# A four-layer hybrid block on one core: expert rows signalled in two parts, buffer fills moved, first loads split, another order at the end of the middle stage

## The chip, the cores and the metric

The kernel runs on one NeuronCore of a Trainium2 chip. Its engines are TensorE (PE, matrix products; PEld is its weight loading), VectorE (DVE), ScalarE (ACT), GpSimd (POOL) and SyncE (SP, which here only issues transfers). Each runs its own instructions in order, and semaphores tie them together. Sixteen DMA engines move data for all of them. The metric is the device time of one execution in microseconds (us). The kernel before has a median of 667.14 us over three runs (664.51 to 667.46).

## The reference, cut to what matters

The input is 16 batches of 256 tokens of width 128. Four layers follow one another, each on the layer-normed result of the last and added to it:

```
x = x + attention_a(norm(x))     # one head, width 128, softmax over 256 keys
x = x + experts(norm(x))
x = x + attention_b(norm(x))     # 16 heads of width 8, causal softmax
x = x + experts(norm(x))         # the same weights again
```

The expert layer routes each of the 4096 tokens to its two best of 8 experts:

```
probs = softmax(x @ gate_w.T + gate_b);  topk_prob, topk_idx = top_k(probs, 2)
for c in range(2):                                  # first choice, then second
    pos   = running count of tokens per expert      # a token beyond CAP = 320 is dropped
    xbuf[idx * CAP + pos] = x                       # unused slots hold zero
    hmid  = relu(xbuf @ W1[e] + b1[e]);  yb = hmid @ W2[e] + b2[e]
    y    += yb[slot of the token] * prob            # for the tokens that were kept
```

## The kernel before, in words

Everything is float32 but the scores of the second attention. The program has four stages. The order of work on each engine is written out: in strings of step names for the two attentions, in code for the experts.

**First stage** (first attention and routing of the first expert layer). The batches go in 8 pairs. The strings `PE_OF_A`, `ACT_OF_A` and `DVE_OF_A` say in which order a unit's steps stand on PE, ACT and DVE, with an offset to the pair. Routing a pair ends in `sidx`, the slot numbers of its 512 tokens and two choices (steps `r_count` and `r_slots` on DVE). POOL then issues 8 indirect transfers per pair (`scatter`, L892), each of which writes 128 rows of `xr` into the slot buffers `xbuf[0][c]` in DRAM. `xr` has room for three pairs, so ACT's normalisation of pair j into `xr` (L732) first waits until the 8 scatters of pair j − 3 have landed (`scat`). SP stores each batch's result to `acc[0]` (L539, 16 stores), in the order in which the batches are done.

**Expert layer** (function `experts`, k = 0 for the first, 1 for the second). 8 experts, each with 2 x 320 slots, seen as 5 row tiles of 128: tiles 0 and 1 hold first choices, 3 and 4 second choices, tile 2 half of each. SP loads an expert's slots with four transfers (L556; `pieces_of_slots` yields the two of choice 0, then the two of choice 1) after all scatters have landed. PE turns the 5 tiles (`tokens`), multiplies by W1 (`hidden`, shared out between ACT and DVE for the relu), and multiplies by W2: 5 tiles x 4 products into two banks of PSUM, with one signal `f_y` at the end. On PE the hidden product of the next expert stands ahead of the second product of this one. DVE adds the bias, multiplies by the routing weights (`weigh`, L1162 to L1166) and signals `f_ye`. POOL then issues 5 indirect transfers per expert (`add`, L907), one per row tile, that add the 128 rows onto the tokens' rows in DRAM. A token may stand among first choices of one expert and second choices of another, so an add waits for the landing of earlier adds that could touch the same row: the first two of an expert for all earlier adds counted in `added_early`, the third (tile 2) for those in `added_late`.

The slot buffers `xbuf[1]` of the second layer and the spare rows behind the output must hold zeros (and harmless row numbers) before that layer's scatters. SP fills them during the first expert layer, behind the loads of expert 4 (L567 to L571): two transfers of 1.31 MB and one of 0.64 MB. The like fill for the first layer is issued by POOL in the first stage.

**Middle stage** (second attention, and routing of the second expert layer). SP brings X back from `acc[0]` once all adds have landed. Queries and keys are split into three bfloat16 parts, stored to `qk_parts` in DRAM, and loaded as stacks `qs` (three transfers) and `ks` (one), half of the heads at a time. Batch 0's first stack is special: ACT issues its keys (step `first_stack`), SP its queries. The first scores of batch 0 wait for all four transfers. Strings `ON_PE`, `ON_ACT`, ... give each engine's order within a unit. After the last batch, `END_OF_C` gives one order of steps that every engine follows: the last batch's attention output (`pv_old`, `t_tile0`, `t_tile1`, `t_turn`, `t_out`) and the routing of the last pair in two parts, `a` for batch 14 and `b` for batch 15. POOL's last 8 scatters follow: four wait for the indices of part a, four for those of part b.

**Second expert layer**: as the first, adding onto the output.

## Time and profile before

The profiled execution took 662.01 us, its span from the first to the last instruction 660.2 us.

| stretch of the span, us | what runs | PE busy | DVE | ACT | POOL | granted TensorE clock |
|---|---|---|---|---|---|---|
| 0 to 124 | first stage | 81.1 | 81.7 | 75.5 | 70.9 | 0.86 |
| 124 to 234 | first expert layer | 81.3 | 31.9 | 18.8 | 62.0 | 0.87 |
| 234 to 555.5 | middle stage | 276.4 | 245.3 | 219.4 | 123.1 | 0.92 |
| 555.5 to 660.2 | second expert layer | 80.7 | 31.8 | 18.8 | 62.0 | 0.89 |

Busy time is in us of the stretch. No engine is busy all the time in any stretch, so shares alone do not say what the end waits for. The chain of waits does: it follows the last instruction back to what released it, and in this profile it changes between engines from stage to stage. A POOL instruction that issues a transfer counts as busy only while it writes the transfer's descriptors (0.97 us for a scatter, 1.55 for an add); the pause of 0.30 between two of them belongs to the issuing.

### The profile page before, as it was taken

How to read it: one execution, taken by the hardware profiler on the slowest of the kernel's cores; microseconds unless marked ns; L12 is line 12 of the kernel's file. 1: busy time of each engine (PE TensorE's matmuls, PEld its weight loads, DVE VectorE, ACT ScalarE, POOL GpSimd, SP SyncE). 2: the span in 40 equal slices, each digit the busy share in tenths (PEclk: the TensorE clock that was granted, in tenths of full speed). 3: DMA queues.
4: the chain of work that ended last, by engine and by line, in shares of the span. 5: the costliest groups of instructions: out<-in, count | busy, mean ns of one | idle time of the engine just before them, and what ended most of it. 6: DMA issues, size and time to landing. Idle time of an engine off the chain costs nothing.

```text
span 660.2 us, 14432 instructions
## 1 busy us (share of the span) xinstructions
PE 519.5 (79%) x4794; PEld 405.7 (61%) x4794; DVE 390.7 (59%) x2302; ACT 332.5 (50%) x743; POOL 317.9 (48%) x401
## 2 busy tenths in 40 slices
PE   5999940199998034899999999999999940999980
PEld 4898830178787021667777777777777630678870
DVE  4799872024432126779888888888988541243331
ACT  5999840022220031578788787878776730222210
POOL 2237777304788800223362727272714144058787
PEclk9999965599998655899999999999999975899996
DMA  3893220228853424334353534343433011236433
GB/s 103 184 307 93 66 69 19 63 58 183 179 72 37 35 56 137 98 110 125 106 152 100 152 109 140 106 141 98 128 96 102 5 57 48 73 66 101 69 37 36
DMA packets 68309, 64.62 MB, mean 98 GB/s; under 512 B 8776, under 2 KB 57537, under 8 KB 68236
## 3 DMA queue, kind: packets, MB, share of 16 engines
q1 hardware_dynamic: 51816, 49.85, 26.1%
q0 software_dynamic: 16336, 13.55, 13.2%
q8 instruction: 39, 0.64, 0.4%
q10 hardware_dynamic: 84, 0.29, 0.2%
q14 instruction: 34, 0.28, 0.1%
HBM read 35.87 MB, written 30.99 MB: 101 GB/s over the span
## 4 chain that ended last, share of the span: by engine, by line
PE 46%; issue 14%; POOL 13%; DVE 10%; DMA 9%; ACT 4%; SPq 2%; POOLq 0%; DVEq 0%; ACTq 0%
PE PS L1269 41%; POOL xbuf L892 8%; PE PS L1266 5%; DMA qs<-qk_parts 3%; DVE junk L1234 2%; DMA qk_parts<-parts 2%; DMA acc<-ye,nums 2%; POOL out L907 2%; SPq L604 1%; DMA xbuf<-xr,sidx 1%; ACT px L833 1%; POOL acc L907 1%; DMA xe<-xbuf 1%; ACT xr L671 1%; POOL res L937 1%
## 5 line engine op out<-in xcount | busy, mean ns | idle before, releaser
L892 POOL DMA_INDIRECT xbuf<-xr,sidx x128 | 125.4, 980 | 98.0 <-DVE sidx L1072 64.1
L1234 DVE CUSTOM_DVE_ANT_0 junk<-PS,causal 128x128 bf16<-128x128 f32 (+1 forms) x512 | 152.8, 353 | 29.4 <-PE PS L1269 26.9
L833 ACT ACTIVATE px<-PS 128x768 f32<-128x768 f32 x128 | 101.8, 803 | 11.9 <-PE PS L1269 11.0
L1269 PE MATMUL PS<-qs,ks 75*128 75x256 bf16 (+1 forms) x512 | 96.8, 248 | 1.0 <-DMA qs<-mpT 0.6
L1269 PE MATMUL PS<-ks,qs 72*128 72x128 bf16 (+1 forms) x512 | 84.6, 255 | 7.2 <-DVE mx L1234 4.3
L907 POOL DMA_INDIRECT acc<-ye,nums x40 | 61.9, 1549 | 47.1 <-DVE nums L1146 27.8
L1269 PE MATMUL PS<-later,ident_b 128*128 128x128 bf16 x512 | 84.6, 221 | 0.0
L1269 PE MATMUL PS<-xeT,w_sb 128*128 128x320 f32 x256 | 80.0, 462 | 5.0 <-issue 2.7
L907 POOL DMA_INDIRECT out<-ye,nums x40 | 62.0, 1549 | 42.2 <-DVE nums L1146 28.6
L1269 PE MATMUL PS<-w_sb,hT 128*128 128x128 f32 x640 | 77.8, 279 | 3.9 <-DVE ye L1166 3.9
L1269 PEld LDWEIGHTS PS<-w_sb,hT 128*128 128x128 f32 x640 | 76.4, 196 | 6.5 <-DVE ye L1166 4.3
L1269 PEld LDWEIGHTS PS<-xeT,w_sb 128*128 128x128 f32 x256 | 47.3, 199 | 32.2 <-DVE hT L1152 8.1
L937 POOL TENSOR_TENSOR res<-qk_f,parts 128x512 f32<-128x512 f32 x14 | 16.3, 1163 | 95.2 <-ACT parts L803 95.1
L1269 PEld LDWEIGHTS PS<-qs,ks 75*128 75x128 bf16 x512 | 50.1, 98 | 11.8 <-issue 3.0
L1269 PE MATMUL PS<-px,va 128*32 128x256 f32 (+1 forms) x1024 | 56.2, 332 | 1.3 <-ACT px L833 1.3
L763 ACT ACTIVATE xeT<-PS 128x512 f32<-128x512 f32 x16 | 9.6, 597 | 94.5 <-PE PS L1266 94.5
L1269 PEld LDWEIGHTS PS<-ks,qs 72*128 72x128 bf16 x512 | 38.0, 99 | 31.0 <-DVE mx L1234 20.3
L769 ACT ACTIVATE hT<-PS,b_sb 128x640 f32<-128x640 f32 x32 | 25.4, 793 | 57.8 <-PE PS L1269 57.8
L1269 PEld LDWEIGHTS PS<-later,ident_b 128*128 128x128 bf16 x512 | 50.5, 99 | 2.8 <-issue 0.3
L1162 DVE TENSOR_TENSOR ye<-PS,b_sb 128x512 f32<-128x512 f32 x16 | 11.1, 692 | 69.2 <-PE PS L1269 56.6
L1152 DVE TENSOR_SCALAR hT<-PS,b_sb 128x640 f32<-128x640 f32 x32 | 28.2, 881 | 39.6 <-PE PS L1269 39.6
L1266 PE MATMUL PS<-ident,xn 128*128 128x128 f32 x64 | 14.2, 306 | 41.2 <-issue 24.6
(155 smaller groups left out, 965.6 us busy)
## 6 DMA issues: line engine op xcount, KB each, us to landing
qs<-qk_parts SPq DMA_DIRECT2D x96, 96.0 KB
ks<-qk_parts SPq DMA_DIRECT2D x31, 288.0 KB
w_sb<-w SPq DMA_DIRECT2D x24, 256.0 KB, 3.2
qk_parts<-parts SPq DMA_DIRECT2D x32, 192.0 KB, 2.4
xe<-xbuf SPq DMA_DIRECT2D x32, 131.0 KB
xbuf<-fill POOLq DMA_DIRECT2D x2, 1310.0 KB
xbuf<-fill SPq DMA_DIRECT2D x2, 1310.0 KB, 12.5
X<-x SPq DMA_DIRECT2D x16, 128.0 KB, 2.4
```

The lines of the kernel that those rows point to most:

```text
L604: sp.dma_start(qs[buf][a * PARTS * HD:(a + 1) * PARTS * HD, :], q_rows).then_inc(st_ld[buf], 16)
L763: nc.scalar.activation(xeT[:, e % 2, 0:4 * P], PS[:, 0, :], ACT.Copy)
L769: nc.scalar.activation(hT[:, e % 2, c, :].rearrange("p (a n) -> p a n", a=2), PS[:, 2:4, 0:CAP], ACT.Relu, bias=b1_sb[:, e * FC + c:e * FC ...
L833: nc.scalar.activation(px[:, n, :, :], PS[:, EXPS + 2 * (n % 2):EXPS + 2 * (n % 2) + 2, 0:SC], ACT.Exp, scale=SCALE).then_inc(e_exp, 1)
L892: nc.gpsimd.indirect_dma_start(out=xbuf[k][s % TOPK], out_offset=bass.IndirectOffsetOnAxis(ap=sidx[:, rp, s:s + 1], axis=0), in_=xr[:, rp, ...
L907: return nc.gpsimd.indirect_dma_start(out=acc[k], out_offset=bass.IndirectOffsetOnAxis(ap=nums[:, n % NB, r:r + 1], axis=0), in_=ye[:, n % ...
L937: nc.gpsimd.tensor_tensor(res[:, :, :], qk_f[:, :, :], parts[:, par, :, 0, :], ALU.subtract).then_inc(c_res, 1)
L1152: nc.vector.tensor_scalar(hT[:, e % 2, c, :].rearrange("p (a n) -> p a n", a=2), PS[:, 4:6, 0:CAP], b1_sb[:, e * FC + c:e * FC + c + 1], 0 ...
L1162: nc.vector.tensor_tensor(y[:, 0:4, :], PS[:, 6, :].rearrange("p (r d) -> p r d", d=D), bias.to_broadcast([P, 4, D]), ALU.add)
L1234: ins = nc.vector.tensor_tensor_reduce(out=junk[:, half, j, c0:c1], in0=PS[:, SCORES + j % 2, c0:c1], in1=causal[:, c0:c1], scale=1.0, sca ...
L1266: return nc.tensor.transpose(dst, src, ident[0:p, 0:p])
L1269: return nc.tensor.matmul(dst, w, x, start=start, stop=stop)
```

## The change

It has four parts.

1. **Expert rows in two parts.** PE's second product takes the row tiles in the order 0 1 2 3 4 for even experts and 3 4 2 0 1 for odd ones, the first two into one bank, the other three into the other, and signals `f_y` after the second and after the fifth. DVE weighs the two and the three separately and signals `f_ye` after each. POOL waits for the first signal before its first two adds (the same two tiles as before) and for the second before the third.
2. **Fills of the second layer's buffers** are issued by SP in the first stage, one after each of the third and fourth pair's stores and the row fill after the fifth's.
3. **First loads.** In both expert layers the second-choice pieces of experts 0 and 1 are issued by ACT, which waits for the scatters itself; SP issues the first-choice pieces. Batch 0's first keys are loaded in two halves by ACT and its queries in two halves by SP (three transfers each); the first four heads' scores wait for the first halves alone (`first_ld`), the fifth head's for the second.
4. **The order `END_OF_C`** is another: the normalisation of part a stands before the tiles of the attention output, part a's gate before `t_out`, and part a's count and slots before part b is turned.

The core of the diff:

```diff
@@ END_OF_C @@
-END_OF_C = ("late late late late pv_old r_statsa r_rsqrta t_tile0 t_tile1 r_newtona r_norma t_turn r_turna t_out "
+END_OF_C = ("late late late late r_statsa r_rsqrta pv_old r_newtona r_norma t_tile0 t_tile1 r_turna t_turn "
...
@@ new and changed helpers @@
+    def load_queries(eng, par, half, h0, h1, signal):
+        buf = 2 * par + half
+        rows = qk_parts[par][0, :, :, half * HU + h0:half * HU + h1, :].rearrange("a d h s -> d a (h s)")
+        for a in range(PARTS):
+            eng.dma_start(qs[buf][a * PARTS * HD:(a + 1) * PARTS * HD, h0 * S:h1 * S], rows).then_inc(signal, 16)
+    def same_first(e):
+        return (0, 1, 2, 3, 4) if e % 2 == 0 else (3, 4, 2, 0, 1)
+    def halves(e):
+        return ((0, 2), (2, RP)) if e % 2 == 0 else ((3, RP), (0, 3))
@@ SP, first stage @@
                 store_x(0, i * 2 + par, par)
+            if 2 <= i < 2 + TOPK:
+                sp.wait_ge(filled, 1)
+                fill_slots(sp, 1, i - 2).then_inc(zeroed, 16)
+            if i == 2 + TOPK:
+                fill_rows(sp, 1).then_inc(zeroed, 16)
@@ SP, experts @@
-                for to, of in pieces_of_slots(e % 2, k, e):
-                    sp.dma_start(to, of).then_inc(xe_ld[e % 2], 16)
+                for piece, (to, of) in enumerate(pieces_of_slots(e % 2, k, e)):
+                    if e >= 2 or piece < 2:
+                        sp.dma_start(to, of).then_inc(xe_ld[e % 2], 16)
...
-                if k == 0 and e == E // 2:
-                    sp.wait_ge(filled, 1)
-                    for c in range(TOPK):
-                        fill_slots(sp, 1, c).then_inc(zeroed, 16)
-                    fill_rows(sp, 1).then_inc(zeroed, 16)
@@ SP, first stack @@
+                load_queries(sp, par, half, 0, HU // 2, first_ld)
+                load_queries(sp, par, half, HU // 2, HU, st_ld[buf])
@@ ACT, experts, ahead of tokens(0) @@
+            for rp, pairs in enumerate((3 + k * NORMED, 3 + k, 2)):
+                act.wait_ge(scat[rp], SCATTERED * pairs + (FILLED if rp < 2 else 0))
+            for e in range(2):
+                n = e + k * E
+                need(act, f_t, n - 1)
+                need(act, f_nw, n - 1)
+                for piece, (to, of) in enumerate(pieces_of_slots(e % 2, k, e)):
+                    if piece >= 2:
+                        act.dma_start(to, of).then_inc(xe_ld[e % 2], 16)
@@ ACT, first stack @@
-                load_keys(act, 0, 0, 0)
+                load_keys(act, 0, 0, 0, HU // 2, first_ld)
+                load_keys(act, 0, 0, HU // 2, HU, st_ld[0])
@@ POOL, experts @@
-                pool.wait_ge(f_ye, n + 1)
                 pool.wait_ge(f_nw, n + 1)
+                pool.wait_ge(f_ye, 2 * n + 1)
                 need(pool, added_early, n * EARLY)
                 for r in same:
                     add(n, r).then_inc(added_early, 16)
+                pool.wait_ge(f_ye, 2 * n + 2)
                 need(pool, added_late, n * LATE)
@@ DVE, weigh @@
-                dve.wait_ge(f_y, n + 1)
...
-                nc.vector.tensor_tensor(y, y, wide(wgts[:, n % NB, :], D), ALU.mult).then_inc(f_ye, 1)
+                for part, (r0, r1) in enumerate(halves(e)):
+                    dve.wait_ge(f_y, 2 * n + part + 1)
+                    st.done(nc.vector.tensor_tensor(y[:, r0:r1, :],
+                                                    PS[:, 7 - part, 0:(r1 - r0) * D].rearrange("p (r d) -> p r d", d=D),
+                                                    bias.to_broadcast([P, r1 - r0, D]), ALU.add))
+                    st.wait()
+                    nc.vector.tensor_tensor(y[:, r0:r1, :], y[:, r0:r1, :], wide(wgts[:, n % NB, r0:r1], D), ALU.mult).then_inc(f_ye, 1)
@@ PE, experts @@
-                for r in range(RP):
-                    if r == RP // 2 + 1 and e + 2 < E:
+                for n_r, r in enumerate(same_first(e)):
+                    if n_r == RP // 2 + 1 and e + 2 < E:
                         tokens(e + 2)
+                    front, back = halves(e)
+                    dst = PS[:, 7, tile(r - front[0])] if n_r < 2 else PS[:, 6, tile(r - back[0])]
                     for c in range(FC):
-                        ins = mm(PS[:, 6 + r // 4, tile(r % 4)], hT[:, par, c, tile(r)], w2_sb[:, e, c, :], c == 0, c == FC - 1)
-                ins.then_inc(f_y, 1)
+                        ins = mm(dst, hT[:, par, c, tile(r)], w2_sb[:, e, c, :], c == 0, c == FC - 1)
+                    if n_r in (1, RP - 1):
+                        ins.then_inc(f_y, 1)
```

What this does to the order of instructions at the places that matter. First SP in the first stage, from the last weights to the first loads of the expert layer; the rows before:

```order
L530 DMA w_sb<-w 128x512 x8
L533 DMA ks<-ones 3x16x128 x4
L539 DMA acc<-X 128x2x128 x16
L549 DMA w_sb<-w 128x512 x2
L556 DMA xe<-xbuf 128x262
```

and now:

```order
L547 DMA w_sb<-w 128x512 x8
L550 DMA ks<-ones 3x16x128 x4
L556 DMA acc<-X 128x2x128 x6
L469 DMA xbuf<-fill 64x8x655
L556 DMA acc<-X 128x2x128 x2
L469 DMA xbuf<-fill 64x8x655
L556 DMA acc<-X 128x2x128 x2
L475 DMA out<-fill 1280x1x128
L556 DMA acc<-X 128x2x128 x6
L571 DMA w_sb<-w 128x512 x2
```

The three fills (L469, L475) now stand between the stores of the first stage (`acc<-X`); before, they stood among the loads of the first expert layer.

Second, POOL at the adds of experts 0 and 1 of the first layer, with the semaphores that an instruction waits for; before:

```order
L907 DMA acc<-ye,nums 5376x128 [waits f_ye,rows_ok,f_nw,x_st1,x_st0]
L907 DMA acc<-ye,nums 5376x128 x4
L907 DMA acc<-ye,nums 5376x128 [waits added_early,f_nw,f_ye]
L907 DMA acc<-ye,nums 5376x128
L907 DMA acc<-ye,nums 5376x128 [waits added_late]
L907 DMA acc<-ye,nums 5376x128 x2
```

and now:

```order
L935 DMA acc<-ye,nums 5376x128 [waits f_nw,rows_ok,f_ye,x_st1,x_st0]
L935 DMA acc<-ye,nums 5376x128
L935 DMA acc<-ye,nums 5376x128 [waits f_ye]
L935 DMA acc<-ye,nums 5376x128 x2
L935 DMA acc<-ye,nums 5376x128 [waits added_early,f_ye,f_nw]
L935 DMA acc<-ye,nums 5376x128
L935 DMA acc<-ye,nums 5376x128 [waits added_late,f_ye]
L935 DMA acc<-ye,nums 5376x128 x2
```

The adds are the same ones in the same order; each expert's third add has gained a wait for `f_ye`, and its first asks for less of it.

Third, DVE at the end of the middle stage, from the count of part a (`wpos`) on; `lg`, `rm` and `sh` are the gate of part b, `sidx` the slot numbers of part a; before:

```order
L1060 TENSOR_TENSOR wpos<-PS,taken 128x32
L1021 TENSOR_TENSOR lg<-PS,gbt 128x16
L1023 TENSOR_REDUCE rm<-lg 128x2
L1025 TENSOR_TENSOR sh<-lg,rm 128x16
L1065 TENSOR_REDUCE posv<-wpos 128x4
L1066 TENSOR_REDUCE tsum<-taken 128x16
L1068 TENSOR_TENSOR taken<-taken,tsum 128x16
L1069 SCALAR_TENSOR_TENSOR slot<-idxf,posv 128x4
L1070 TENSOR_SCALAR over<-posv 128x4
L1072 TENSOR_TENSOR sidx<-slot,over 128x4
```

and now:

```order
L1089 TENSOR_TENSOR wpos<-PS,taken 128x32
L1094 TENSOR_REDUCE posv<-wpos 128x4
L1095 TENSOR_REDUCE tsum<-taken 128x16
L1097 TENSOR_TENSOR taken<-taken,tsum 128x16
L1098 SCALAR_TENSOR_TENSOR slot<-idxf,posv 128x4
L1099 TENSOR_SCALAR over<-posv 128x4
L1101 TENSOR_TENSOR sidx<-slot,over 128x4
L1050 TENSOR_TENSOR lg<-PS,gbt 128x16
L1052 TENSOR_REDUCE rm<-lg 128x2
L1054 TENSOR_TENSOR sh<-lg,rm 128x16
```

The gate of part b, which waits for PE and ACT, no longer stands between the count and the slot numbers of part a.

## Rows read from the trace of the kernel before

**Rows 1.** POOL's scatters of the first stage: summary, then timeline (start, us, instruction, idle before).
```profile
L892 POOL DMA_INDIRECT xbuf<-xr,sidx x64: 971/972/1066, 41.3 to 121.8; - x64
...
50.31 0.97 POOL L892 DMA_INDIRECT xbuf<-xr,sidx  x1 [0.30 <-DVE sidx L1072]
...
72.01 0.97 POOL L892 DMA_INDIRECT xbuf<-xr,sidx  x1 [0.30 <-issue]
```
**Rows 2.** Timeline of the first stage on DVE, ACT and SP.
```profile
68.50 0.17 DVE L1072 TENSOR_TENSOR sidx<-slot,over 128x8 int32<-128x8 f32 x1
...
55.55 1.65 ACT L732 ACTIVATE xr<-X,anmr,arstd 128x128 f32<-128x128 f32 x4 [0.23 <-DVE anmr L464]
...
46.84 2.40 SPq L539 DMA_DIRECT2D acc<-X  x3
```
**Rows 3.** Timeline of POOL's adds in the first expert layer.
```profile
166.51 1.54 POOL L907 DMA_INDIRECT acc<-ye,nums  x1 [6.98 <-DMA acc<-ye,nums]
...
230.24 1.54 POOL L907 DMA_INDIRECT acc<-ye,nums  x1 [0.30 <-issue]
```
**Rows 4.** Chain of waits, then POOL's DMA queue from 154 to 161 and 161 to 168.
```profile
157.99 11.76 DMA acc<-ye,nums
...
q0 software_dynamic: 20, 0.01, 1.1%
...
q0 software_dynamic: 497, 0.23, 26.3%
```
**Rows 5.** Timeline of PE: second products of expert 0 (both layers) and expert 6 (second).
```profile
142.60 2.84 PE L1269 MATMUL PS<-w_sb,hT 128*128 128x128 f32 x24
...
574.84 2.84 PE L1269 MATMUL PS<-w_sb,hT 128*128 128x128 f32 x24
...
632.79 4.63 PE L1269 MATMUL PS<-w_sb,hT 128*128 128x128 f32 x40
```
**Rows 6.** Timeline of POOL's adds in the second expert layer: experts 0 and 6.
```profile
582.87 1.59 POOL L907 DMA_INDIRECT out<-ye,nums  x1 [28.58 <-DVE nums L1146]
...
640.18 1.54 POOL L907 DMA_INDIRECT out<-ye,nums  x1 [0.31 <-issue]
```
**Rows 7.** Timeline of DVE: expert 0 is weighed, second layer.
```profile
580.15 0.69 DVE L1162 TENSOR_TENSOR ye<-PS,b_sb 128x512 f32<-128x512 f32 x1 [4.22 <-PE PS L1269]
580.75 0.28 DVE L1164 TENSOR_TENSOR ye<-PS,b_sb 128x128 f32<-128x128 f32 x1
581.07 0.82 DVE L1166 TENSOR_TENSOR ye<-ye,wgts 128x640 f32<-128x640 f32 x1
```
**Rows 8.** Chain of waits at the second expert layer's first loads (start, us, what).
```profile
555.53 0.33 SPq L556
...
557.08 2.44 DMA xe<-xbuf
```
**Rows 9.** First keys and queries: timelines of ACT, SP and PE, and the chain.
```profile
248.33 1.61 ACTq L495 DMA_DIRECT2D ks<-qk_parts  x1
...
250.54 0.77 SPq L495 DMA_DIRECT2D ks<-qk_parts  x1
...
252.68 0.69 PE L1266 MATMUL PS<-ident,xn 128*128 128x128 f32 x2 [6.43 <-ACT xn L671]
...
249.86 4.78 DMA qs<-qk_parts
```
**Rows 10.** End of the middle stage: timelines of POOL and DVE, and the chain.
```profile
544.39 0.96 POOL L892 DMA_INDIRECT xbuf<-xr,sidx  x1 [8.05 <-DVE sidx L1072]
...
540.84 0.19 DVE L1060 TENSOR_TENSOR wpos<-PS,taken 128x32 f32<-128x32 f32 x1 [0.68 <-PE PS L1269]
...
543.46 0.16 DVE L1072 TENSOR_TENSOR sidx<-slot,over 128x4 int32<-128x4 f32 x1
546.06 0.16 DVE L1072 TENSOR_TENSOR sidx<-slot,over 128x4 int32<-128x4 f32 x1
...
553.33 2.15 DMA xbuf<-xr,sidx
```

31 lines of the change are left out of this document (14 added, 17 removed).

## The prediction

> **What bounds the kernel now.** I read the chain of waits first, then Pool's timeline in the three places where the chain stays on Pool, then PE, DVE and SyncE beside them. Three stretches matter.
>
> First stage: Pool issues 64 scatters back to back from 41.3 to 121.8 us [rows 1], one every (121.8 − 41.3)/63 = 1.28 us, and nothing stands between them. The stage ends when Pool ends, whatever PE does. The reader is to see the start of each group of eight: the ninth begins at 51.6, and pair 3's first (the 25th) at 72.01, while its indices were written at 68.50 + 0.17 [rows 1, 2].
>
> First expert layer: Pool stands 6.98 us for the landing of earlier adds, then runs without a pause to its last add at 230.24 [rows 3]: 34 steps in 63.73 us, 1.87 each. The stand is the fill of the second layer's buffers: the add of 157.99 took 11.76 us to land [rows 4].
>
> Second expert layer: there are no fills, and Pool waits for PE. PE's second products start at 574.84 for expert 0 and 632.79 for expert 6 [rows 5], 57.95/6 = 9.66 us per expert, a little over Pool's 5 x 1.87 = 9.35. Pool begins expert 0 only at 582.87, 8 us after PE began its product, because all five row tiles must be multiplied and weighed first; its expert 6 begins at 640.18 [rows 6], and ten adds later the kernel is over.
>
> **The change part by part.** The sum is made against the profiled execution: 662.01 us, its span of 660.2 and 1.8 around it. That is 5.1 under the median of the runs shown, 667.14; I carry the difference over to that median unchanged.
>
> *Rows signalled and added in two parts.* The first part is 2 of 5 tiles, 8 of 20 products: 0.4 x 4.63 = 1.85 us after expert 6's start [rows 5]. DVE then adds the bias over 256 columns, between 0.28 (128) and 0.69 (512), so 0.42, and multiplies 256 of 640 columns, 0.33 to 0.42 of 0.82; with about 0.1 to start, 0.95 [rows 7]. From DVE's end to Pool's first add it took 582.87 − 581.89 = 0.98. So expert 6 is ready for Pool at 632.79 + 1.85 + 0.95 + 0.98 = 636.57 instead of 640.18. Is Pool free then? It is, since PE's 9.66 per expert exceeds Pool's 9.35, and the second part of expert 5 is signalled about 6 us before, time for its three adds (5.6). The ten adds follow as before: −3.6. DVE has one instruction more per expert, under work it waits for anyway, and PE the same products in another order. Behind Pool's new second wait stand only adds, and the landing waits keep two adds ahead of them as now. Range −3.0 to −4.1 (DVE's part 0.5 to 1.5).
>
> *Fills moved, first expert layer.* With the fills gone this layer runs as the second does. Expert 0's product starts at 142.60, so expert 6's at 142.60 + 57.95 = 200.55, its first add at 204.3, the last at 204.3 + 9 x 1.87 = 221.2 instead of 230.24: −9.0. Of this, without the split, expert 6 would start 65.34 after the first product as in the second layer, at 207.9, last add 224.8: the fills alone are 5.4 and the split 3.6. Range −8.3 to −9.5.
>
> *Fills moved, first stage.* They now stand on SyncE behind the sixth, eighth and tenth store. SyncE's fifth to seventh store run from 46.84 to 49.24 [rows 2], so the first fill is issued near 48.5 and moves from about 50 to 57; the second follows at 58 to 65. While the first fill ran in the expert layer (154 to 161), Pool's queue had 1.1% of the engines' time against 26.3% in the next 7 us [rows 4]: it was hardly served. The scatter of 50.31, pair 0's last, would land at 52.5 and now near 58. ScalarE's normalisation of pair 3 needs that landing and runs at 55.55 [rows 2]: 2.7 late. Pair 3's indices have 72.01 − 0.98 − 68.67 = 2.4 to spare, and later pairs more. What is left is little: +0.5. If the scatters are served beside the fill it is 0; if every fill starves them, +10 (the second rival).
>
> The Trainium skill, page "DMA: Bandwidth & Descriptors", section "Queues, rings and completion order", says that each DMA engine goes round the queues that have work, one packet from each. By that the scatters would only wait a turn, this term would be 0 and the sum 0.5 lower. The 1.1% above does not agree with it, the 26.3% does.
>
> *First loads on two queues, twice.* SyncE now issues four loads ahead of the last landing: the last starts at 557.08, 1.55 after the first, and lands 2.44 later [rows 8]. With two per queue SyncE's second starts about 0.37 after its first (0.33 to issue), a gain of up to 1.18 per layer. ScalarE's price for a load is seen once: 1.61 for the keys, where SyncE takes 0.77 for the same shape [rows 9]. At twice SyncE's price ScalarE's second piece starts near 0.75 after its first: −0.6 to −0.8. At 1.61 each, its second starts no sooner than now, and four issues (6.4) hold up its copy of the first tile: +1. I take −0.6 per layer, −1.2 (from −2.4 to +2).
>
> *First keys and queries in halves.* The last query load lands at 249.86 + 4.78 = 254.64, and the first scores follow [rows 9]. Half as many bytes are there sooner, but PE first has two transposes at 252.68 to 253.37 that wait on ScalarE, so at most 1.27 is to be had. If ScalarE's second key load costs another 1.61, these transposes end at 254.98: +0.3. The other loads of this start move back by three issues, 2 to 2.3 us on SyncE; eight score pairs cover that. I take −0.4 (−1.3 to +1.5).
>
> The Trainium skill, same page, section "Rules for kernel authors", advises against cutting one transfer in two, since both halves use the same engines. By that this term is 0 and the sum 0.4 higher.
>
> *Order at the end of the middle stage.* Pool's last eight scatters start at 544.39, after the first part's indices of 543.46, and the last lands at 553.33 + 2.15 = 555.48 [rows 10]. The second part's indices are written by 546.22, only 1.8 after Pool began: Pool ends the stage, since the first part's indices come late. In the new order they come straight behind the count, which was at 540.84 and itself moves up with the earlier normalisation. If four scatters are through by 547.0, the end is 546.22 + 0.77 + 3 x 1.28 + 2.15 = 552.98: −2.5 (0.77 is Pool's hand-over, 544.39 − 543.62). This needs indices by 541.1. With the count unmoved they come at about 541.6: −2.0. The second part itself may come 0.9 earlier (the first part's steps no longer stand behind the tiles) or later (it now stands behind the first part's gate). I take −2.5 (−1.1 to −3.4).
>
> Sum: −9.0 − 3.6 + 0.5 − 1.2 − 0.4 − 2.5 = −16.2. So 662.0 becomes 645.8, and the median 667.1 becomes 650.9.
>
> **The rivals.**
> 1. *The early signal pays nothing*: DVE reaches the first part no sooner, or Pool's second wait spreads the adds. Then both layers lose 3.6: −9.0, 658.1. For it: DVE's and Pool's instructions run in order, so one late wait holds all. Against: DVE idles 4.22 us ahead of the weighing in rows 7.
> 2. *All three fills starve the scatters.* Two slot fills take 14 us (154 to 168), the row fill has half the bytes of one, 3.4: pair 0's landing goes to about 68, pair 3's normalisation is 12.5 late, less 2.4 to spare: +10 in place of +0.5, 660.5. For it: 1.1% in rows 4. Against: 26.3% right behind it.
> 3. *Slower: Pool itself stands while its queue isn't served.* Place: first stage from 50 us, where Pool has no slack at all. Price: all of the fill time, 17.4 us, or up to twice that where stores and scatters take turns with it; it decides from 16.7 us for a loss, from 20 for one over 0.5%. At twice the time, 667.1 − 16.7 + 34.8 = 685. Against: in the expert layer Pool went on issuing into the unserved queue until it met a landing wait, and scatters have none.
> 4. *No change*: the 6.98 is paid elsewhere in the first expert layer and the rest cancels; 665 to 669.
>
> **How the numbers follow.** Forecast 0.78, rivals 0.07, 0.10, 0.03, 0.02. About 0.5% (3.3 us) is what a measurement of this kernel can tell from no change. Rivals 1 and 2 are still faster: 0.95 in all, rounded down to 0.94; same 0.04, slower 0.02 (rival 3 beyond 20 us). The terms' own best ends give −20.7, or 646.4; with a run of the kernel before nearer its lowest, 645. Upwards the range takes in rival 1: 658.
>
> **What the profile after would show.** First stage: Pool's last scatter near 122, with ScalarE waiting about 3 us for a scatter near 55; a last scatter at 130 means rival 2. First expert layer: adds without a gap of several us, the last near 220. Second layer: groups of two and three adds, the first about 23 us after the last scatter landed, where it is 27.4 now (582.87 − 555.48). End of middle stage: the two index writes 4 to 6 us apart with Pool's four scatters between. The forecast is wrong if the adds of a later expert begin no sooner after its product than now, or if the first stage grows by more than 3 us.

## The result, and the profile after

The changed kernel takes 647.38 us in the median of four runs (644.92 to 650.6), the kernel before beside it 665.83 (661.44 to 667.46): a ratio of 0.9732 with a 95% interval of 0.9692 to 0.9772, or 18 us. The forecast was 650.9, range 645 to 658; it took 16.2 off a median of 667.14, and 18 came off. One run of all (655.33, in the section on the first loads on SyncE alone) fell into the chip's slower state and is left out of the ratio there. Two more sets of the same kernel, below, gave 647.73 against 664.36 and 645.44 against 664.02.

The profiled execution of after took 650.6 us, its span 648.8, the longest of its four runs. Against the profiled execution of before, which is itself 3.8 under the median of its kernel here, it is only 11.4 us shorter. So the stages are read from three profiles of the changed kernel. This table goes by Pool's last instruction of each stage; its last row is the start of Pool's last add of all:

| start of Pool's last instruction, us | before | after | second profile | third profile | predicted change |
|---|---|---|---|---|---|
| first stage, last scatter | 121.78 | 124.61 | 122.65 | 122.09 | +0.5 |
| from there to the last add, first expert layer | 108.46 | 98.26 | 99.02 | 98.12 | -9.6 |
| from there to the last scatter, middle stage | 323.09 | 323.34 | 321.19 | 321.64 | -2.9 |
| from there to the last add, second layer | 103.61 | 99.31 | 99.13 | 98.72 | -4.2 |
| all | 656.94 | 645.52 | 641.99 | 640.57 | -16.2 |

The first expert layer gained 9.4 to 10.3 where 9.6 were forecast, the second 4.3 to 4.9 where 4.2 were. The first stage lost 0.3 to 2.8, and the middle stage, in which 2.9 were expected, gave between 1.9 and nothing. Part of the spread in the first stage is its start: Pool's first scatter begins at 41.26 in before and at 41.17, 40.83 and 41.58 in the three. From there to the last scatter it takes 80.52 in before and 83.44, 81.82 and 80.51 in the three, so the fills cost this stage 2.9, 1.3 and nothing.

**Expert layers.** Timelines of after: Pool's first and last add of the first layer; then the second layer's PE (second products of experts 0 and 6), DVE (first part of expert 0) and Pool (first add, one of the long ones, expert 6's first add, last add).

```profile
149.24 1.58 POOL L935 DMA_INDIRECT acc<-ye,nums  x1 [23.65 <-DVE ye L1196]
...
222.87 1.54 POOL L935 DMA_INDIRECT acc<-ye,nums  x1 [0.30 <-issue]
...
567.69 2.84 PE L1299 MATMUL PS<-w_sb,hT 128*128 128x128 f32 x24
...
624.61 4.63 PE L1299 MATMUL PS<-w_sb,hT 128*128 128x128 f32 x40
...
569.77 0.42 DVE L1192 TENSOR_TENSOR ye<-PS,b_sb 128x256 f32<-128x256 f32 x1 [1.00 <-PE PS L1299]
570.23 0.43 DVE L1196 TENSOR_TENSOR ye<-ye,wgts 128x256 f32<-128x256 f32 x1
...
571.67 1.59 POOL L935 DMA_INDIRECT out<-ye,nums  x1 [24.49 <-issue]
...
592.65 1.79 POOL L935 DMA_INDIRECT out<-ye,nums  x1 [0.31 <-issue]
...
628.75 1.54 POOL L935 DMA_INDIRECT out<-ye,nums  x1 [0.30 <-issue]
...
645.52 1.54 POOL L935 DMA_INDIRECT out<-ye,nums  x1 [0.30 <-issue]
```

In the first layer the gap of [rows 3] is gone. In the second, Pool's first add starts 571.67 - 567.69 = 3.98 after PE's product; in [rows 5, 6] it was 582.87 - 574.84 = 8.03. Its 40 adds then follow without a stop, the last 73.85 us after the first, where before it was 74.07 with small pauses. PE takes (624.61 - 567.69)/6 = 9.49 per expert instead of 9.66, although it shows no wait between these products in either profile. The rows that changed with it are DVE's. Between two experts DVE applies the relu to half of the hidden product (`hT`); before (first row) and after:

```profile
592.04 0.88 DVE L1152 TENSOR_SCALAR hT<-PS,b_sb 128x640 f32<-128x640 f32 x1
...
584.54 0.88 DVE L1181 TENSOR_SCALAR hT<-PS,b_sb 128x640 f32<-128x640 f32 x1 [0.40 <-PE PS L1299]
```

Before, this relu stood straight behind the weighing and began 2.57 after PE began the hidden product (at 589.47), which took 4.85. Now DVE is idle for 0.40 ahead of it, it begins 2.36 after that product (at 582.18), and the product takes 4.64. Both are 0.21 less.

**First stage.** Timelines of after, Pool (pair 0's last scatter, pair 3's first), ScalarE, DVE and SyncE's queue, and the summary of all scatters' landings.

```profile
50.22 0.97 POOL L920 DMA_INDIRECT xbuf<-xr,sidx  x1 [0.30 <-DVE sidx L1101]
...
74.84 0.97 POOL L920 DMA_INDIRECT xbuf<-xr,sidx  x1 [3.23 <-DVE sidx L1101]
...
58.41 1.65 ACT L750 ACTIVATE xr<-X,anmr,arstd 128x128 f32<-128x128 f32 x4 [3.17 <-DMA xbuf<-xr,sidx]
...
73.90 0.17 DVE L1101 TENSOR_TENSOR sidx<-slot,over 128x8 int32<-128x8 f32 x1
...
47.37 0.72 SPq L469 DMA_DIRECT2D xbuf<-fill  x1
...
51.66 2.36 SPq L469 DMA_DIRECT2D xbuf<-fill  x1
...
DMA to landing us min/median/max: 2.1/2.2/9.5
```

ScalarE's wait came as predicted: its normalisation of pair 3 starts at 58.41, 2.86 later than in [rows 2]. But pair 3's indices are 5.4 later (73.90 against 68.50), and Pool, whose scatters ran unbroken before, stands idle for 3.23. What happened between shows in the stretches behind the wait: before (first two rows), after (next two), and the third profile of the changed kernel (last two). The columns are busy us of PE, PEld, DVE, ACT and POOL with instruction counts, PEclk (TensorE's granted clock, 1.00 is 2.4 GHz and 0.50 is 1.2), DMA share and GB/s.

```profile
58.00:62.00 4.00, 4.00 (x29) 3.48 (x28) 3.83 (x19) 3.62 (x11) 3.09 (x4) 1.00 0.32 94
62.00:66.00 4.00, 3.94 (x30) 3.55 (x29) 3.76 (x32) 3.76 (x12) 3.08 (x4) 1.00 0.25 75
...
58.00:62.00 4.00, 1.89 (x13) 1.83 (x14) 2.03 (x11) 3.59 (x10) 3.09 (x4) 0.93 1.00 230
62.00:66.00 4.00, 4.00 (x16) 3.55 (x16) 2.97 (x15) 3.18 (x10) 3.09 (x4) 0.50 0.99 247
...
58.00:62.00 4.00, 2.04 (x17) 1.89 (x16) 2.62 (x17) 3.70 (x10) 2.91 (x3) 1.00 0.99 227
62.00:66.00 4.00, 4.00 (x27) 3.39 (x26) 3.85 (x21) 3.97 (x13) 2.97 (x4) 1.00 0.99 238
```

Behind ScalarE's wait PE stood idle for 2.47 us in after; its clock then fell to 0.50, and 16 products filled the stretch from 62 to 66 that held 30 before. In the third profile PE stood 1.96, the clock stayed at 1.00, and Pool had no gap, although ScalarE there waited a second time, 1.43 for a scatter of pair 1. Pair 0's scatters were through by 58.4 in both, so rival 2, by which this wait lasts to 68, falls. The Trainium skill (page "TensorE: Matmul & The Clock Gate", section 'Part 1: The HAM clock gate (the "warmup" mystery)') says that the same kernel can have different numbers of slow products from run to run; these two profiles of one kernel agree, with 16 products and 27 from 62 to 66.

The starving is in the queues' table from 50 to 56 us, share of the engines' time, before (first row) and after:

```profile
q0 software_dynamic: 171, 0.36, 18.2%
...
q1 hardware_dynamic: 479, 1.13, 94.3%
q0 software_dynamic: 19, 0.04, 2.3%
```

**Middle stage.** Timelines of after: ScalarE's third and fourth copy of the queries (in before 267.75 and 284.34), then DVE's two index writes and Pool's first of the last eight scatters; last, the stretches of after around its third copy, columns as above.

```profile
259.73 0.60 ACT L829 ACTIVATE qk_f<-PS 128x512 f32<-128x512 f32 x1 [6.04 <-PE PS L1299]
278.30 0.60 ACT L829 ACTIVATE qk_f<-PS 128x512 f32<-128x512 f32 x1 [0.84 <-PE PS L1299]
...
536.37 0.16 DVE L1101 TENSOR_TENSOR sidx<-slot,over 128x4 int32<-128x4 f32 x1
...
541.07 0.16 DVE L1101 TENSOR_TENSOR sidx<-slot,over 128x4 int32<-128x4 f32 x1
...
537.30 0.96 POOL L920 DMA_INDIRECT xbuf<-xr,sidx  x1 [4.69 <-DVE sidx L1101]
...
258.00:262.00 4.00, 4.00 (x21) 2.67 (x21) 2.55 (x19) 1.46 (x3) 1.05 (x1) 0.50 0.45 135
262.00:266.00 4.00, 4.00 (x29) 3.23 (x27) 2.95 (x21) 3.23 (x6) 2.60 (x9) 0.50 0.03 7
266.00:270.00 4.00, 4.00 (x33) 2.82 (x32) 1.95 (x13) 1.82 (x4) 0.00 (x0) 0.54 0.47 131
```

At the end of the stage the two index writes are 4.70 apart, as forecast, where they were 2.60 in [rows 10], and Pool's eight scatters run through. The gain was lost at the other end. From the third to the fourth copy after takes 18.57 where before took 16.59: PE is at 0.50 almost to 270, some 10 us past the third copy, where before it rose 2 us past it. From the fourth of the 16 copies to the last, where the instructions are unchanged, it took 200.4 in before, 203.2 in after, 201.2 and 201.1 in the other two profiles; PE waits there for query loads, 1.0 us in all in before, 2.4 in after, 1.4 and 1.9 in the other two.

**First loads.** Chain of waits of after, first expert layer (two rows), then the second (one row):

```profile
126.89 0.35 ACTq L798
...
127.27 3.37 DMA xe<-xbuf
...
548.81 3.43 DMA xe<-xbuf
```

The load that the chain goes through is issued 0.4 after ScalarE's first instead of 1.55 after SyncE's, but takes 3.4 to land instead of the 2.44 of [rows 8].

### The profile page after: what moved, and what is told of

Read it like the earlier page. It is cut to its first block, busy times and chain, and to the rows that moved or that the text cites. A ratio compares the mean times of both kernels' runs of the same rounds, so it can differ in the third digit from the quotient of the medians.

```text
span 648.8 us, 14472 instructions
## 1 busy us (share of the span) xinstructions
PE 523.0 (81%) x4794; PEld 408.7 (63%) x4794; DVE 397.4 (61%) x2318; ACT 333.3 (51%) x743; POOL 319.3 (49%) x401
## 4 chain that ended last, share of the span: by engine, by line
PE 54%; issue 11%; POOL 10%; DVE 10%; DMA 8%; ACT 4%; SPq 2%; ACTq 0%; POOLq 0%; DVEq 0%
PE PS L1299 48%; PE PS L1296 6%; POOL xbuf L920 5%; DMA qs<-qk_parts 2%; DMA qk_parts<-parts 2%; DMA xbuf<-xr,sidx 2%; DVE junk L1264 2%; POOL out L935 2%; SPq L502 1%; DMA xe<-xbuf 1%; DVE abn L1116 1%; POOL res L966 1%; POOL parts L969 1%; SPq L495 1%; DMA qs<-mpT 1%
## 5 line engine op out<-in xcount | busy, mean ns | idle before, releaser
L1299 PE MATMUL PS<-qs,ks 75*128 75x256 bf16 (+1 forms) x512 | 98.2, 251 | 1.3 <-DMA qs<-mpT 1.2
L1299 PE MATMUL PS<-xeT,w_sb 128*128 128x320 f32 x256 | 78.7, 463 | 3.7 <-issue 2.7
L935 POOL DMA_INDIRECT out<-ye,nums x40 | 63.5, 1587 | 36.4 <-issue 35.2
L1299 PE MATMUL PS<-w_sb,hT 128*128 128x128 f32 x640 | 76.2, 275 | 2.5 <-DVE ye L1196 2.5
L1299 PEld LDWEIGHTS PS<-w_sb,hT 128*128 128x128 f32 x640 | 74.8, 192 | 5.1 <-DVE ye L1196 2.9
L1192 DVE TENSOR_TENSOR ye<-PS,b_sb 128x256 f32<-128x256 f32 (+1 forms) x32 | 15.7, 492 | 52.1 <-PE PS L1299 50.2
L1299 PEld LDWEIGHTS PS<-px,va 128*32 128x32 f32 x1024 | 30.8, 110 | 19.1 <-issue 6.1
```

Of the source, the lines that this page charges most:

```text
L935: return nc.gpsimd.indirect_dma_start(out=acc[k], out_offset=bass.IndirectOffsetOnAxis(ap=nums[:, n % NB, r:r + 1], axis=0), in_=ye[:, n % ...
L1192: st.done(nc.vector.tensor_tensor(y[:, r0:r1, :], PS[:, 7 - part, 0:(r1 - r0) * D].rearrange("p (r d) -> p r d", d=D), bias.to_broadcast([ ...
L1299: return nc.tensor.matmul(dst, w, x, start=start, stop=stop)
```

## Experiments

The first four kernels ran side by side, then the next four, then the last four, each set on a chip of its own and with the kernel before (median 664.36, 664.32 and 664.02).

**The changed kernel again.** No edit.

> The changed kernel once more, nothing altered, as the yardstick for the three beside it. In its first profile the stretch from the first expert layer's last add to the last scatter of the middle stage was 323.3 us, 0.25 longer than before, though its end was 3.4 shorter. Theory A: the 3.6 that are missing were that run's own (PE's clock rose 16 us after the first scores where it took 9 before, and loads landed up to 1 us later every second batch). Then this profile shows 319.7 to 322 for the stretch, and the first stage's last scatter again near 124.6. Theory B: halving the first keys and queries pushes the loads behind them and costs it every time. Then it is 323 again. Time by either 645 to 650.

647.73 us (646.69 to 652.34), ratio 0.9765 (0.9732 to 0.9798). The middle stretch was 321.19, so theory A's size holds for it, but only for the waits on loads: the 18.6 between third and fourth copy came again (258.42 to 277.03). The late clock is not one run's accident. The last scatter of the first stage came at 122.65 and not near 124.6 again, so that part of the expectation missed.

**Fills back in the first expert layer.**

```
-            if 2 <= i < 2 + TOPK:
-                sp.wait_ge(filled, 1)
-                fill_slots(sp, 1, i - 2).then_inc(zeroed, 16)
...
+                if k == 0 and e == E // 2:
+                    sp.wait_ge(filled, 1)
+                    for c in range(TOPK):
+                        fill_slots(sp, 1, c).then_inc(zeroed, 16)
```

> The changed kernel with the fills of the second layer's buffers back in the first expert layer. Theory A (what the trace after shows): the first stage gives back 2.8 us (last scatter near 121.8, no wait of 3 us on ScalarE, PE's clock at 1.00 from 62 to 68), and the first expert layer pays 5.4 to 6.6 again, with a gap of several us ahead of an add. Net 2.6 to 3.8 slower than the changed kernel beside it: about 650 to 651. Rival, the prediction's own sizes (0.5 and 5.4): 4.9 slower, 652.3. A second rival, that the gap goes with the split alone since adds come in smaller groups: no gap, 2.8 faster than the changed kernel, 644.6.

654.75 us, ratio 0.9855 (0.9823 to 0.9887): 7.0 slower than the changed kernel beside it by the medians, 6.0 by the ratios, whose intervals leave about 3 to 9 open (an estimate from the two intervals). So the time refuses only the second rival, by which this kernel is faster; the stages say more. (The profiled executions are 4.5 apart; the middle stage of this one was 2.4 shorter.) Timeline of Pool's adds:

```profile
167.21 1.54 POOL L935 DMA_INDIRECT acc<-ye,nums  x1 [7.68 <-DMA acc<-ye,nums]
...
174.33 1.54 POOL L935 DMA_INDIRECT acc<-ye,nums  x1 [1.89 <-DMA acc<-ye,nums]
```

Pool stands twice, against that rival, and the layer takes 106.20 from last scatter to last add, 7.2 to 8.1 more than with the fills gone. The two edits are not independent. The long stand ends when earlier adds land, and that came at nearly the same moment in both kernels that have the fills here: 45.1 after the last scatter in this one (167.21 - 122.07), 44.7 in before (166.51 - 121.78), although this one's first add started 4.1 sooner (24.65 after the last scatter against 28.75). Pool gets two more adds out ahead of the stand, but then stands a second time, 1.89 where before had 0.95. So of what the split is worth without the fills, 4.0 to 4.9 by the next experiment, 2.3 is left (108.46 - 106.20). In the first stage ScalarE's wait is gone (0.22) and the last scatter is at 122.07.

**Rows in one part again.**

```
-                    for part, (r0, r1) in enumerate(halves(e)):
-                    dve.wait_ge(f_y, 2 * n + part + 1)
+                dve.wait_ge(f_y, n + 1)
...
-                pool.wait_ge(f_ye, 2 * n + 1)
+                pool.wait_ge(f_ye, n + 1)
```

> The changed kernel with the expert rows signalled and added in one part, as before. Theory A: both expert layers lose 3.6 us each, the early start of Pool on each expert: 7.2 slower than the changed kernel beside it, about 654.6; the first add of the second layer starts 27 us after the last scatter landed where it is 23.3 with the parts. Rival: the first layer's gain came from the fills alone and Pool's row there has no use for the early signal: 3.6 slower, 651.

657.49 us, ratio 0.9885 (0.9857 to 0.9913): 9.8 slower than the changed kernel beside it by the medians, 8.0 by the ratios. Rival 1 of the prediction falls, and 3.6 per layer was too little. PE and Pool in the second layer:

```profile
569.83 2.84 PE L1297 MATMUL PS<-w_sb,hT 128*128 128x128 f32 x24
...
577.86 1.59 POOL L935 DMA_INDIRECT out<-ye,nums  x1 [28.81 <-DVE nums L1174]
```

The first add is 8.03 after the product again. The first layer takes 103.06 (changed kernel 98.1 to 99.0) and the second 103.84 (98.7 to 99.3): the split is worth 4.0 to 4.9 in the one and 4.5 to 5.1 in the other. PE is back at 57.94 from expert 0 to expert 6 (57.95 before, 56.92 with the parts), and DVE's relu at 2.57 and PE's hidden product at 4.85. And 103.06 against the 108.46 of before is what the fills alone are worth, with 0.2 of the first loads: 5.4.

**Old order at the end of the middle stage.** The table of names `END_OF_C` is that of before.

> The changed kernel with the old order at the end of the middle stage. Theory A (trace after): Pool's last eight scatters started 3.4 us earlier against the eight before them; that is given back: 3.4 slower, about 650.8. The prediction's own size: 2.5 slower. Rival: what the order gains is lost again in the second layer, whose first loads and weights are bound by something else: no change beyond 1 us.

650.28 us, ratio 0.9781 (0.9751 to 0.9811): 2.55 slower than the changed kernel beside it by the medians, near the prediction's size; but by the ratios it is 1.1, and the two intervals overlap, so the time does not show it. The place does. In its profile DVE's two index writes and Pool's first of the last eight scatters:

```profile
536.36 0.16 DVE L1101 TENSOR_TENSOR sidx<-slot,over 128x4 int32<-128x4 f32 x1
538.96 0.16 DVE L1101 TENSOR_TENSOR sidx<-slot,over 128x4 int32<-128x4 f32 x1
...
537.30 0.96 POOL L920 DMA_INDIRECT xbuf<-xr,sidx  x1 [8.05 <-DVE sidx L1101]
```

Pool's wait is 8.05 as in [rows 10] and 4.69 in after: 3.4 in the place itself.

**Late fills.** SyncE issues the fills behind all its stores, once pair 4's scatters have landed, and no longer between the stores.

```
+            if k == 0:
+                sp.wait_ge(filled, 1)
+                sp.wait_ge(scat[1], 2 * SCATTERED + FILLED)
+                for c in range(TOPK):
+                    fill_slots(sp, 1, c).then_inc(zeroed, 16)
+                fill_rows(sp, 1).then_inc(zeroed, 16)
```

> The changed kernel with the fills of the second layer's buffers later in the first stage: SyncE issues them when the scatters of pair 4 have landed (near 94 us), behind all stores and the first two weight loads. Theory A: the first stage's loss is the starving of pair 0's scatters, on which ScalarE's normalisation of pair 3 waits, and PE's clock behind it. From 94 us no normalisation waits for a scatter any more, so Pool's last scatter is back at 121.8 (122.65 and 124.61 in the two profiles of the changed kernel) with no gap among the scatters and PE's clock at 1.00 from 58 to 68; the fills are through by 113, 9 us before the first expert loads: 0.9 to 2.8 faster than the changed kernel, 645 to 647. Rival: the scatters of the stage's last third starve instead and land late, the first expert loads start after 126 where they started 2.2 after the last scatter: 2 or more slower than the changed kernel.

645.30 us (643.47 to 646.4), ratio 0.9709 (0.9688 to 0.9730). ScalarE's normalisation of pair 3, and PE behind it (columns as above):

```profile
55.38 1.65 ACT L751 ACTIVATE xr<-X,anmr,arstd 128x128 f32<-128x128 f32 x4 [0.22 <-DVE anmr L464]
...
62.00:66.00 4.00, 3.94 (x29) 3.61 (x28) 3.76 (x33) 3.76 (x12) 3.08 (x4) 1.00 0.22 67
```

The last scatter starts at 121.75. The late fills starve scatters too (Pool's queue has 0.4% of the engines from 94 to 100), but nothing waits for those scatters: the one wait for a scatter that the stage shows, 0.53 at 83, stands in before too. From first scatter to last it takes 80.68, as before. So the place, not the amount, made the first stage's loss.

**First keys and queries whole again.**

```
-                load_queries(sp, par, half, 0, HU // 2, first_ld)
-                load_queries(sp, par, half, HU // 2, HU, st_ld[buf])
+                load_queries(sp, par, half, 0, HU, st_ld[buf])
...
-                load_keys(act, 0, 0, 0, HU // 2, first_ld)
-                load_keys(act, 0, 0, HU // 2, HU, st_ld[0])
+                load_keys(act, 0, 0, 0, HU, st_ld[0])
...
```

> The changed kernel with the first keys and queries loaded whole again. In all four kernels so far that have the halves, the first scores begin 0.8 sooner against the stage's start; in three of the four profiles PE's clock then rises some 10 us after the third query copy and the stretch from there to the fourth takes 18.6 us; in the fourth (fills back) and before it took 16.6. Theory A: the late rise has to do with when the stage starts, not with the halves: whole loads give the 0.8 back and at most the clock's rise at the same time swallows it: 0 to 0.8 slower. Theory B: the three loads pushed back by the halves cause it: the stretch is 16.6 again, 1.2 faster. Time 646 to 649.

649.47 us, ratio 0.9769 (0.9748 to 0.9789). ScalarE's third and fourth copy:

```profile
260.64 0.60 ACT L828 ACTIVATE qk_f<-PS 128x512 f32<-128x512 f32 x1 [6.04 <-PE PS L1297]
279.21 0.60 ACT L828 ACTIVATE qk_f<-PS 128x512 f32<-128x512 f32 x1 [0.85 <-PE PS L1297]
```

The stretch is 18.57 without the halves too: theory B falls. From the first to the third copy it takes 25.05, the changed kernel 24.6: the halves are worth 0.4. Before took 25.41; the other 0.36 are not accounted for.

**First loads on SyncE alone again.**

```
-                    if e >= 2 or piece < 2:
-                        sp.dma_start(to, of).then_inc(xe_ld[e % 2], 16)
+                    sp.dma_start(to, of).then_inc(xe_ld[e % 2], 16)
...
```

> The changed kernel with the first loads of each expert layer on SyncE alone again. Theory A (trace after): from the first load's issue to the first copy of its weights it took 3.95 and 3.84 us where it took 4.15 and 4.02 before: 0.2 per layer, 0.4 slower in all, which the times can't show; the profile shows 4.0 to 4.2 again. The prediction's size: 0.6 per layer, 1.2 slower. Rival: ScalarE's own issues (0.35 to 0.79 each) hold it up: 0 or faster.

649.65 us (644.69 to 655.33), ratio 0.9758 (0.9726 to 0.9790), which can't show 0.4. From the first load's issue to DVE's first copy it takes 4.12 and 4.05; after 3.95 and 3.84, before 4.15 and 4.02. Theory A: 0.2 per layer. Chain of waits, second layer:

```profile
547.61 2.47 DMA xe<-xbuf
```

Issued one behind another the last load lands in 2.47; issued together (above) it needs 3.4. The second queue saves 1.2 of issuing and gives 1.0 back in landing.

**Idle products ahead of the middle stage's scores**, on top of the late fills. An idle product is one whose result nothing reads.

```
+        def warm(times):
+            for n in range(times):
+                mm(PS[:, EXPS + n % 4, 0:2 * P], ident[:, :], wc_sb[:, 0:2, :])
...
+                if turns.n == 3:
+                    warm(14)
```

> The kernel with the late fills, and 14 products of 128x128 by 256 columns whose result nothing reads, put on TensorE ahead of the third pair of transposes of the middle stage, where TensorE has nothing to do for 7 us before its first scores (4 such took 1.89 at half clock, so 14 take 6.6 there and 3.4 at full). Theory A: the 2.0 us that the changed kernel loses between the third and the fourth query copy (18.6 against 16.6) is the late rise of PE's clock, and work on PE before the first scores brings the rise forward: the stretch is 16.6 or less, 2.0 faster than with the late fills alone. Rival: the clock does not rise for this, or falls again before the scores: no gain, and up to 1 us lost where the 14 products hold up the transposes.

645.63 us, ratio 0.9711 (0.9686 to 0.9736), like the late fills alone. The stretches, columns as above:

```profile
236.00:246.00 10.00, 7.94 (x41) 5.99 (x39) 5.04 (x26) 3.47 (x8) 0.00 (x0) 1.00 0.43 135
246.00:252.00 6.00, 3.67 (x17) 1.17 (x16) 4.94 (x33) 0.37 (x1) 0.00 (x0) 0.51 0.36 111
```

The clock is at 1.00 while the products run and falls as soon as the scores begin; it comes back after 266, and the stretch from third to fourth copy takes 19.73. The rival held.

**The changed kernel beside the late fills and two more.** No edit.

> The changed kernel unaltered, beside the three kernels of this call and on the same chip: about 648. Both theories expect its first stage's last scatter between 122.6 and 125.3, with a wait of near 3 us on ScalarE for a scatter of pair 0, and PE at half clock for 3 to 7 us behind it.

645.44 us (644.21 to 649.95), ratio 0.9723 (0.9684 to 0.9762). Its profile is the third of the table: ScalarE waits 2.66, the clock does not fall, Pool has no gap and the last scatter is at 122.09. The parts of the expectation on the clock and on the last scatter missed, and this told most about the term: it is the prediction's case, unmixed.

> The late fills once more, now beside the changed kernel on the same chip. Theory A (the fills starved pair 0's scatters and nothing else is lost later): 0.9 to 3.5 us faster than the changed kernel beside it, last scatter of the first stage at 121.8 to 122. Rival: the 2.4 by which it was faster were a chance of the runs: within 1 us of the changed kernel. In its first profile PE's clock in the middle stage rose at 259 instead of 266 to 272; if that belongs to this kernel it does so again, if it is a chance it does not.

647.21 us, ratio 0.9729 (0.9696 to 0.9762): 1.8 slower than the changed kernel beside it, although its first stage ends at 121.08. The rival held: what the late fills save is below what these runs can tell, and no version is shown to beat the changed kernel. The clock rose early again, third to fourth copy 16.62.

**Idle products in the first stage's gap.**

```
+                if g == 3:
+                    k, dst = bank(p)
+                    for _ in range(10):
+                        mm(dst[:, 0:2 * P], ident[:, :], wqkv_sb[:, 0:2 * P])
```

> The changed kernel, with ten products of 128x128 by 256 columns that nothing reads, put on TensorE ahead of the transposes of pair 3, where it stands idle for 2.5 us while ScalarE waits for the starved scatter. Theory A (the larger part of the first stage's loss is PE's clock, which falls to half after that idle time): the clock stays at 1.00 from 60 to 68, ScalarE still waits 3 us, but the first scatter of pair 3 starts 0.3 to 0.6 later than before (72.3 to 72.6) instead of 72.9 to 75.5, and the last scatter at 122.1 to 122.4: 0.5 to 2.8 faster than the changed kernel beside it. Rival (the later delay is the second fill's, whose time starves pair 1's scatters too): the clock stays but pair 3's first scatter is as late as in the changed kernel.

645.50 us, ratio 0.9705 (0.9674 to 0.9736). Timeline of PE, then the stretch:

```profile
57.91 4.56 PE L1299 MATMUL PS<-wqkv_sb,ident 128*128 128x256 f32 x20
62.31 0.60 PE L1296 MATMUL PS<-ident,xr 128*128 128x128 f32 x4
...
62.00:66.00 4.00, 4.00 (x31) 3.75 (x30) 2.07 (x8) 3.20 (x9) 2.96 (x4) 1.00 0.98 219
```

The clock stayed at 1.00, as theory A has it. But the ten products run as 20, 4.56 us, and hold up the transposes of pair 3 by about 1.7: its first scatter starts at 73.56, not by 72.6. The run shows that PE's work keeps the clock up; what that is worth it does not show, since 73.56 lies within what the changed kernel has without these products (72.33 to 74.84), and so it does not decide between theory A and its rival.

**Idle products among the first scores too**, one behind every second of batch 0's, on top of the late fills and the 14 ahead of the scores.

```
+            if isinstance(b, int) and b == 0 and j % 2:
+                mm(PS[:, EXPS + j // 2 % 4, 0:2 * P], ident[:, :], wc_sb[:, 0:2, :])
```

> The late fills, the 14 idle products ahead of the middle stage's first scores, and one such product more behind every second of its first 16 scores. With the 14 alone PE's clock stayed at 1.00 to 246 and fell again under the sparse scores, until 267. Theory A: with PE denser through the scores the clock stays at or comes back to 1.00 well before 260, and the stretch from the third to the fourth query copy takes 16.6 or 16.8 instead of 18.6 or 19.7: up to 2 us faster than the changed kernel's late rise. Rival: the added products stand in front of the scores at half clock and cost 8 x 0.45 = 3.6 of which little is hidden: slower by 1 to 3 us than the late fills alone.

647.00 us, ratio 0.9725 (0.9690 to 0.9759). Stretches, columns as above:

```profile
246.00:252.00 6.00, 4.20 (x27) 2.14 (x26) 5.25 (x38) 0.37 (x1) 0.00 (x0) 1.00 0.44 113
252.00:258.00 6.00, 3.67 (x25) 2.42 (x26) 3.25 (x25) 1.10 (x3) 1.15 (x1) 0.98 0.56 155
258.00:264.00 6.00, 6.00 (x50) 4.35 (x49) 4.54 (x30) 3.59 (x7) 2.50 (x8) 0.50 0.21 56
```

Through the scores the clock holds, and the third copy comes 1.9 sooner (22.72 after the first instead of 24.61). Then it falls to 0.50 in the very stretch that is short of it, which takes 19.86. Neither theory: gained and given back.

## Why the prediction was right, and where its steps missed

The time was right because the two large terms were, and partly by luck, because the misses had both signs. By its own steps:

- *Fills moved, first expert layer*: 5.4 forecast, 5.4 measured without the split. What the step did not say is that the two are not a plain sum: with the split in place the fills cost 7.2 to 8.1, since the stand they cause ends at nearly the same moment whether Pool began early or late.
- *Rows in two parts*: forecast 3.6 per layer, measured 4.0 to 4.9 and 4.5 to 5.1. The early signal itself came near its size: at expert 6 Pool's first add stood 7.39 behind the start of PE's product in the second layer (640.18 - 632.79) and stands 4.14 now (628.75 - 624.61), where 3.78 was forecast, so it gives 3.25. The step that missed is PE's 9.66 per expert, which the prediction left as it was. PE now takes 9.49, 1.0 less over the six experts, and 3.25 + 1.0 is the 4.3 of the table. With the relu at 2.49 or 2.57 after the start of the hidden product (before, and the rows in one part) that product takes 4.77 or 4.85; with the relu at 2.36 (the changed kernel) it takes 4.64, from the third expert's on. So the weighing in one part came ahead of the relu for 0.13 or 0.21 too long, and PE lost the same; that PE waits there for the relu is read from these equal amounts, as no wait is shown.
- *Fills moved, first stage*: forecast +0.5, measured 0, 1.3 and 2.9 from first scatter to last. The starving (2.3% of the engines for Pool's queue), ScalarE's lateness (2.7 forecast; 2.75, 2.55 and 2.86 in the same order against its 55.55 in before) and the slack of 2.4 were right. The missing step is PE's clock. From the normalisation to the indices it takes 12.95 before, and 12.48 in the third profile, where the clock holds; 13.82 in the second, with the clock at 0.72 from 62 to 66, and 15.49 in after, with 0.50 there. The sum for after: 2.86 + (15.49 - 12.95) - 2.4 of slack = 3.0, measured 2.9. Over all profiles the last scatter starts at 122.09 to 125.23 with the fills in this place (eight) and at 121.08 to 122.02 with late fills (four); from first scatter to last that is 80.51 to 83.85 against 80.53 to 80.68. That the clock makes the difference is read from these profiles; the run with idle products in the gap, made to show it, did not. The other rule that the prediction weighed, one packet from each queue in turn (the Trainium skill, page "DMA: Bandwidth & Descriptors", section "Queues, rings and completion order"), does not agree with equal turns of what the profile counts as packets: from 50 to 56 us SyncE's queue had 479 and Pool's 19.
- *First loads on two queues*: forecast 0.6 per layer, measured 0.2. The step took the landing of the last of four loads issued one behind another, 2.44, for that of loads issued together, 3.4.
- *First keys and queries in halves*: forecast 0.4, measured 0.4 from the first copy to the third. The 0.4 was a choice between bounds of -1.3 and +1.5, so that it came out to the tenth is luck. The rule of the same page (section "Rules for kernel authors") that the prediction weighed against it speaks of two transfers to disjoint partition halves, which share the same engines. Here the halves are heads, and the first scores need only the first half.
- *Order at the end*: forecast 2.5, measured 3.4 in its place; the time can't tell it from nothing. The first part's indices come 3.4 sooner against the eight scatters ahead of them, the far end of the term's bounds, and the second part's are still in time for Pool's fifth scatter.
- *Not in the sum at all*: the late clock in the middle stage, +2.0 in after and +2.0 and +2.6 in its other two profiles. The step "eight score pairs cover that" was right for the loads; what PE's clock would do in this stage was not asked.

What decides when the clock rises there stays open. It rose 1 to 2 us past the third copy in five profiles (before, the fills back, the late fills twice, the idle products in the first stage) and 9 to 11 us past it in eight; the kernel with products among the scores went its own way. The stretch from third to fourth copy goes with it: 16.6 to 16.8 in the five, 18.6 to 19.7 in the eight. The halves are not the cause, and idle products ahead of the scores did not bring the rise forward. The chip is not it either: each of the three sets of experiments, on one chip each, has early and late ones. Two things go with the late rise, and neither without exception. In the five early profiles PE did not stand in the first stage; but the kernel with idle products ahead of the scores did not stand there either and rose late. And in seven of the eight late ones the clock had already been at 1.00 once for some us ahead of the first scores (in after near 240), in four of the five early ones not; the kernel with the rows in one part and before are the exceptions. These are hints and no proof.

## What to carry to other kernels

Where a producer hands over in one piece to an engine that then runs without a pause, count an early hand-over at the first piece, and look also at what the engine in between does next: here its shorter pieces let the producer go on sooner, for 1.0 of the 4.3. The lead reaches the end only if nothing else makes the consumer stand until a moment of its own; with the fills in the layer 2.3 of it was left. A bulk transfer beside small scatters is cheap only where nobody waits for those scatters, so place it by who waits, not by where the queues look empty. And a wait of 2 or 3 us on an engine that feeds TensorE must be priced with TensorE's clock behind it: nearly the same wait cost nothing in one execution and 2.9 in another.

## What the hardware showed that was not expected

A scatter that lands in 2.2 us in the median took up to 9.5 while a fill of 1.31 MB was under way on SyncE's queue, and Pool went on issuing at its 1.28 us all the while.

TensorE's granted clock fell to 0.50 after a stand of 2.47 us in one profile and stayed at 1.00 after one of 1.96 in another of the same kernel. In the five other profiles with this wait and no idle products, PE stood 2.50 to 3.75 and the clock fell. In the middle stage it stayed low for some 10 us of nearly unbroken work in eight profiles of fourteen (in after it is at 0.54 from 266 to 270).

Of Pool's five adds per expert one now takes 1.79 instead of 1.54 in most experts of the second layer (mean 1587 ns, before 1549), with the same shape and no wait shown.

ScalarE's issue of the first keys, 1.61 for all of them in [rows 9], took 2.45 for the two halves.
